# First product of a conditioned residual pair without its normalisers, with five buffers for the second weight

**Profiler page.** The page is one execution under the profiler, slowest core; times in us unless marked ns, Lnnn a source line. Parts: engine busy times, 40 slices in busy tenths (PEclk is TensorE's granted clock), DMA queues, the critical chain, the costliest instruction groups (busy, mean ns, idle before and its releaser), DMA issues.

```text
span 325.9 us, 3742 instructions
## 1 busy us (share of the span) xinstructions
PE 310.5 (95%) x1466; PEld 240.0 (74%) x1466; DVE 131.6 (40%) x217; ACT 135.5 (42%) x206; POOL 23.9 (7%) x41
## 2 busy tenths in 40 slices
PE   8979987968999899999999999999999999999995
PEld 7845543534688788888888888888888888888883
DVE  2777422111566535434452562714181309231300
ACT  4633313004284636445464374524451436233421
POOL 2460000000041010010010010001000000000000
PEclk9999998999999999999999999999999999999999
DMA  6914779698004146456636645511551156105313
GB/s 199 408 45 143 264 264 361 233 332 333 6 2 129 64 149 206 173 184 193 202 157 205 211 135 189 194 64 64 195 193 64 41 186 226 64 7 189 129 66 129
DMA packets 13441, 53.78 MB, mean 165 GB/s; under 512 B 2016, under 2 KB 2016, under 8 KB 11248
## 3 DMA queue, kind: packets, MB, share of 16 engines
q1 hardware_dynamic: 8816, 36.76, 34.2%
q10 hardware_dynamic: 4608, 16.78, 12.7%
HBM read 36.76 MB, written 16.78 MB: 164 GB/s over the span
## 4 chain that ended last, share of the span: by engine, by line
PE 84%; DMA 10%; DVE 4%; issue 1%; ACT 0%; SPq 0%; DVEq 0%
PE tile L750 54%; PE tile L646 11%; PE aux L673 10%; DMA stream<-in_w2u 8%; PE acc L628 4%; PE aux L663 2%; DMA w1s<-in_w1n 2%; DVE qs L561 1%; PE aux L599 1%; DVE rtmp L443 1%; DVE rtmp L446 1%; PE aux L711 1%; DVE rs L451 0%; DVE lns L493 0%; PE tile L592 0%
## 5 line engine op out<-in xcount | busy, mean ns | idle before, releaser
L750 PE MATMUL tile<-xs,qs 128*128 128x512 f32 x768 | 177.5, 389 | 0.8 <-DVE qs L561 0.8
L750 PEld LDWEIGHTS tile<-xs,qs 128*128 128x128 f32 x768 | 144.1, 188 | 31.1 <-DVE qs L561 1.3
L351 ACT ACTIVATE stream<-tile,dts 128x512 f32<-128x512 f32 x64 | 44.0, 688 | 77.1 <-PE tile L750 77.1
L518 DVE TENSOR_TENSOR xs<-xr,xs 128x1024 fp32r<-128x1024 f32 x32 | 38.9, 1225 | 66.8 <-ACT xs L304 66.2
L646 PE MATMUL tile<-rs,w0s 128*128 128x512 f32 x240 | 59.9, 400 | 0.0
L646 PEld LDWEIGHTS tile<-rs,w0s 128*128 128x128 f32 x240 | 44.4, 190 | 19.1 <-issue 10.1
L261 ACT CAST rs<-rtmp 128x512 fp32r<-128x512 f32 x32 | 19.8, 623 | 47.4 <-PE tile L646 31.1
L451 DVE TENSOR_TENSOR rs<-rtmp,rs 128x512 fp32r<-128x512 f32 x32 | 21.9, 688 | 40.2 <-ACT rs L261 39.9
L304 ACT CAST xs<-xr 128x1024 fp32r<-128x1024 f32 x32 | 33.2, 1050 | 5.1 <-ACT stream L351 5.1
L673 PE MATMUL aux<-rs,w0s 128*128 128x512 f32 x144 | 34.9, 391 | 0.0
L673 PEld LDWEIGHTS aux<-rs,w0s 128*128 128x128 f32 x144 | 26.8, 188 | 6.1 <-DVE rs L451 0.6
(11 more groups left out here) (92 smaller groups left out, 96.1 us busy)
## 6 DMA issues: line engine op xcount, KB each, us to landing
stream<-in_w2u SPq DMA_DIRECT2D x16, 1024.0 KB, 4.8
xr<-in_xT SPq DMA_DIRECT2D x32, 512.0 KB, 3.8
out<-stream ACTq DMA_DIRECT2D x32, 512.0 KB, 2.9
w1s<-in_w1n SPq DMA_DIRECT2D x4, 256.0 KB, 4.5
base<-in_w0T SPq DMA_DIRECT2D x4, 256.0 KB, 6.0
base<-in_wm SPq DMA_DIRECT2D x1, 1024.0 KB, 7.0
base<-in_b2q SPq DMA_DIRECT2D x1, 32.0 KB, 6.8
cond<-in_condT SPq DMA_DIRECT2D x1, 16.0 KB, 1.7
```

The lines of the kernel that those rows point to most:

```text
L351: nc.scalar.activation(pairs[:, m % 4, o % 2], tiles[n % BANKS][:], ACT.Copy, scale=dts[:, b, o:o + 1]).then_inc(bank_free, 1)
L518: nc.vector.tensor_tensor(xs[:, h, 1, 2 * cp:2 * cp + 2, :], xr[:, cp], xs[:, h, 0, 2 * cp:2 * cp + 2, :].bitcast(F32), ALU.subtract).then ...
L750: last = nc.tensor.matmul(tiles[n % BANKS][:], qs[:, b % 2, u, cc, cols], xs[:, h, v, cc], start=cc == 0 and (u, v) == (0, 0), stop=cc == ...
```

**Starting point.**

| what | us |
|---|---|
| median of 3 timed runs | 332.81 |
| lowest and highest of them | 328.89 and 514.44 |
| the profiled execution's own time | 327.92 |
| its span, first to last instruction | 325.9 |
| TensorE busy (share of the span) | 310.5 (95%) |
| ScalarE busy | 135.5 (42%) |
| VectorE busy | 131.6 (40%) |
| GpSimd busy | 23.9 (7%) |

**Task.**

```python
# layer 0: base matrix plus a rank-8 matrix per batch, made by a small net
ae = layernorm(cond) * ln_g + ln_b
h = gelu(ae @ w1 + b1)
xw = h @ w2 + b2                        # (8, 8192): x_a and x_b, each (8, 512, 8)
layer = base_layer + einsum('bdr,bkr->bdk', x_a, x_b)
x = x + (x + einsum('btc,bco->bto', x, layer))
# layer 1: modulated weight with a norm per output column
ys = cond / sqrt(512)
d = rsqrt((ys * ys) @ (weight * weight) + 1e-8)
x = x + einsum('bsi,io->bso', x * ys[:, None, :], weight) * d[:, None, :]
```

**Change tried.**

1. The first base product (b = 0) is made without the normalisers: R_0 is only diag(ys) W1 (`r_scale` returns early), so it needs `cond`, W1 and W0 alone. Its part with diag(1/d) is added later: `fix_first` computes (2I + W0) diag(1/d_0) for each block from an untransposed copy of W0 (`w0n`, 1 MB more to load, into the room of `w0raw`) and from `spare`, a bank in which four products with ones spread 1/d over all partitions.
2. The narrow products and transposes for the norms and for the hidden net move from before the first product, or behind its first step, into it (`first_base` and `early`). The dummy products go from 29 to 13.
3. W0 transposed, `prm` and `b2q` are issued by ScalarE's queue, ahead of its table load.
4. The second weight has five buffers (four in `stream`, now twice as large, and `xr`, in which x is loaded later). Unit u is loaded when unit u-5 has been read. The units stand behind other steps: 2, 3, 3, 3, 3, 1 and 1, between b 1, kc 0 and b 3, kc 2.
5. Evictions and casts on ScalarE, and the builds of R_1 to R_4 on VectorE, are reordered; the chain behind unit 15 runs beside b 3, kc 3 and b 4. All four rank tiles of b = 0 stand behind step 2 of b 4, in banks of their own, and wait for `fix_first`. The first main tile waits for the low parts one by one.
6. Results have eight pair buffers instead of four, and the last pair is stored in two halves.

The core of the diff:

```diff
-W2_AFTER = {(0, 1): 1, (0, 2): 1, (0, 3): 1, (1, 0): 1, (1, 1): 1, (1, 2): 2, (1, 3): 2,
-            (2, 0): 2, (2, 1): 2, (2, 2): 2, (2, 3): 1}
...
+STREAMS = 5
+PAIRS = 8
+W2_AFTER = {(1, 0): 2, (1, 2): 3, (2, 0): 3, (2, 2): 3, (3, 0): 3, (3, 1): 1, (3, 2): 1}
...
-        stream = sb("stream", [P, 2, KC, D])
...
+        w0nat = base[:, 4]
...
+        streams = [stream[:, i] for i in range(4)] + [xr[:].rearrange("p c k n -> p (c k) n")]
+        ab, ct, c_part = stream[:, 0, 0], stream[0:64, 0, 1], stream[0:64, 0, 2]
...
+        spare = ctx.enter_context(nc.psum_tensor("spare", [P, D], F32))
...
+        def rank_bank(b, cc):
+
+            return (aux[0], aux[1], spare, acc2)[cc] if b == 0 else aux[cc % 2]
...
             def load_w2(unit):
-                if unit >= 2:
-                    sp.wait_ge(acc2_steps, 1 + unit - 1)
-                sp.dma_start(stream[:, unit % 2], w2u[unit]).then_inc(w2_loaded[unit % 2], 16)
+                at = unit % STREAMS
+                if unit >= STREAMS:
+                    sp.wait_ge(acc2_steps, 1 + unit - STREAMS + 1)
+                sp.dma_start(streams[at], w2u[unit]).then_inc(w2_loaded[at], 16)
...
+                else:
+                    sp.wait_ge(acc2_steps, 1 + UNITS - 1)
...
-            for kc in range(KC):
-                sp.dma_start(w0raw[:, kc], w0T[:, kc]).then_inc(w0_loaded[kc], 16)
-            for i, column in enumerate((b1c, lngc, lnbc)):
-                sp.dma_start(prm[:, i], column).then_inc(prm_loaded, 16)
...
-            sp.dma_start(b2s, b2q).then_inc(b2_loaded, 16)
...
+            sp.wait_ge(w0_lo, KC)
+            sp.dma_start(w0nat, w0n).then_inc(w0n_loaded, 16)
...
+            for kc in range(2):
+                nc.scalar.dma_start(w0raw[:, kc], w0T[:, kc]).then_inc(w0_loaded[kc], 16)
+            for i, column in enumerate((b1c, lngc, lnbc)):
+                nc.scalar.dma_start(prm[:, i], column).then_inc(prm_loaded, 16)
+            for kc in range(2, KC):
+                nc.scalar.dma_start(w0raw[:, kc], w0T[:, kc]).then_inc(w0_loaded[kc], 16)
+            nc.scalar.dma_start(b2s, b2q).then_inc(b2_loaded, 16)
...
+            w0_high(0)
+            r_high(0, 0)
+            act.wait_ge(ln_step, 5)
+            nc.scalar.activation(lns[:, 12, 0:B], lns[:, 2, 0:B], ACT.Sqrt).then_inc(ln_root, 1)
+            w1_square(0)
+            w0_high(1)
+            r_high(0, 1)
+            w1_square(1)
+            w1_square(2)
+            w0_high(2)
+            r_high(0, 2)
+            w1_square(3)
+            w0_high(3)
+            r_high(0, 3)
+            act.wait_ge(d2_done, 1)
+            nc.scalar.copy(d2_rows, aux[1][:, 0:P]).then_inc(d2_copied, 1)
+            act.wait_ge(d_step, 1)
+            nc.scalar.activation(lns[:, 4], lns[:, 3], ACT.Sqrt).then_inc(d_root, 1)
+            nc.scalar.activation(lns[:, 15, 0:1], ones[:, 0:1], ACT.Gelu)
+            act.wait_ge(h_done, 1)
+            nc.scalar.copy(h_rows, aux[1][:, P:2 * P]).then_inc(h_copied, 1)
+            r_high(1, 0)
+            r_high(1, 1)
+            act.wait_ge(z_ready, 1)
+            nc.scalar.activation(lns[:, 15], lns[:, 11], ACT.Gelu).then_inc(h_ready, 1)
+            r_high(1, 2)
+            evacuate_base(0)
+            r_high(1, 3)
+            for b in (1, 2):
                 for kc in range(KC - 1):
                     r_high(b + 1, kc)
                 evacuate_base(b)
                 r_high(b + 1, KC - 1)
...
-            for b in range(3):
-                base_step(b)
+            for kc in range(KC - 1):
+                r_high(4, kc)
...
-            r_high(4, 0)
+            evacuate_base(3)
+            r_high(4, 3)
             act.wait_ge(c_done, 1)
             nc.scalar.copy(c_part, aux[1][64:128, :]).then_inc(c_halved, 1)
+            x_high(0, 0, 0)
+            act.wait_ge(c_step, 1)
+            nc.scalar.copy(csp[0:64, :], ct).then_inc(c_hi, 1)
             squared_rows(asq, 0, acc2, 1)
             squared_rows(asq, 1, aux[0], 2)
-            act.wait_ge(c_step, 1)
-            nc.scalar.copy(csp[0:64, :], ct).then_inc(c_hi, 1)
-            nc.scalar.copy(csp[64:128, :], ct).then_inc(c_hi, 1)
-            r_high(4, 1)
-            r_high(4, 2)
-            evacuate_base(3)
-            r_high(4, 3)
             squared_rows(csq, 0, acc2, 3)
             squared_rows(csq, 1, aux[0], 4)
-            x_high(0, 0, 0)
...
+                alone = m == B * KC - 1
+                if o % 2 == 1 or alone:
+                    part = slice(o % 2, o % 2 + 1) if alone else slice(0, 2)
                     act.wait_ge(bank_free, n + 1)
-                    nc.scalar.dma_start(out[b, h, o // 2], pairs[:, m % 4]).then_inc(stored[m % 4], 16)
+                    nc.scalar.dma_start(out[b, h, o // 2, :, part],
+                                        pairs[:, m % PAIRS, part]).then_inc(stored[m % PAIRS], 16)
...
+                if b == 0:
+                    scaled.then_inc(r_eyed, 1)
+                    return
+                scaled.then_inc(r_scaled, 1)
+                dve.wait_ge(r_scaled, n - KC + 1)
...
+            dve.wait_ge(consts_ready, 1)
+            add_two(0)
+            dve.wait_ge(w1_loaded[0], 16)
+            r_scale(0, 0)
             dve.wait_ge(sum_done, 3)
             step(nc.vector.tensor_scalar(row(2, B), aux[0][:, 64:64 + B], 1.0 / D, LN_EPS, ALU.mult, ALU.add))
+            r_low(0, 0)
+            add_two(1)
+            dve.wait_ge(w1_loaded[1], 16)
+            r_scale(0, 1)
...
+            r_low(0, 1)
+            add_two(2)
+            dve.wait_ge(w1_loaded[2], 16)
+            r_scale(0, 2)
+            dve.wait_ge(prm_loaded, 48)
+            step(nc.vector.tensor_tensor(by_chunk(8), by_chunk(1), over_chunks(0), ALU.mult))
...
+                                    ALU.add).then_inc(ae_ready, 1)
+            r_low(0, 2)
+            add_two(3)
+            dve.wait_ge(w1_loaded[3], 16)
+            r_scale(0, 3)
+            r_low(0, 3)
...
+            r_scale(1, 0)
+            r_scale(1, 1)
+            r_low(1, 0)
+            for kc in range(KC):
+                nc.vector.tensor_scalar(d_spread[:, kc], ident[:], dinv[:, 0, kc:kc + 1], None,
+                                        ALU.mult).then_inc(spread_ready, 1)
+            r_scale(1, 2)
+            r_low(1, 1)
...
-            for b in range(1, 4):
-                r_build(b)
+            r_scale(1, 3)
+            r_low(1, 2)
+            r_low(1, 3)
+            r_build(2)
+            r_build(3)
+            r_scale(4, 0)
+            r_scale(4, 1)
+            r_low(4, 0)
+            r_scale(4, 2)
+            r_low(4, 1)
+            r_scale(4, 3)
+
+            def fix_first(cc):
+
+                dve.wait_ge(w0n_loaded, 16)
+                blk = w0nat[:, cc, cc * P:(cc + 1) * P]
+                nc.vector.scalar_tensor_tensor(blk, ident[:], 2.0, blk, ALU.mult, ALU.add).then_inc(first_fixed, 1)
+                dve.wait_ge(first_fixed, 3 * cc + 1)
+                dve.wait_ge(spread_done, 1)
+                nc.vector.tensor_tensor(w0nat[:, cc], spare[:], w0nat[:, cc], ALU.mult).then_inc(first_fixed, 1)
+                dve.wait_ge(first_fixed, 3 * cc + 2)
+                dve.wait_ge(bank_free, cc + 1)
+                nc.vector.tensor_tensor(base[:, 0, cc], base[:, 0, cc], w0nat[:, cc], ALU.add).then_inc(first_fixed, 1)
...
+            r_low(4, 2)
...
-            r_scale(4, 1)
-            r_low(4, 0)
+            fix_first(0)
+            fix_first(1)
+            r_low(4, 3)
...
-            dve.wait_ge(c_hi, 2)
+            x_low(0, 0, 0)
+            dve.wait_ge(c_hi, 1)
             nc.vector.tensor_tensor(csp[64:128, :], ct, csp[0:64, :].bitcast(F32), ALU.subtract).then_inc(c_lo, 1)
-            r_scale(4, 2)
-            r_low(4, 1)
-            r_scale(4, 3)
-            r_low(4, 2)
-            r_low(4, 3)
-            x_low(0, 0, 0)
+            fix_first(2)
+            fix_first(3)
             x_low(0, 0, 1)
...
-            for cc in range(KC):
-                p_sum(0, cc)
-            for cc in range(KC):
-                q_low(0, cc)
+            p_sum(0, 0)
+            p_sum(0, 1)
+            q_low(0, 0)
+            p_sum(0, 2)
+            q_low(0, 1)
+            p_sum(0, 3)
+            q_low(0, 2)
+            q_low(0, 3)
...
-            warm_up(2)
-            pe.wait_ge(ysq_ready, 1)
-            narrow(0, ysq, w1sq, ready=w1sq_ready).then_inc(d2_done, 1)
-            warm_up(2)
-            pe.wait_ge(d2_copied, 1)
-            pe.wait_ge(consts_ready, 1)
-            nc.tensor.transpose(aux[0][:, P:2 * P], d2_rows, ident[:]).then_inc(d2_turned, 1)
-            warm_up(16)
+            warm_up(4)
...
+            def first_base(between):
+                for kc in range(KC):
+                    for u, v in ((0, 0), (0, 1), (1, 0)):
+                        if (u, v) == (0, 0):
+                            pe.wait_ge(w0_hi, kc + 1)
+                            pe.wait_ge(r_hi, kc + 1)
```

(57 more changed lines are left out.)

131 lines of the change are left out of this document (42 added, 89 removed).

**Forecast.** TensorE was taken as the bound, so the question was how much earlier the main product starts. Terms summed to -10.05 there and -10.65 with the tail: 317.3 from the profiled 327.92, given as 317.5, range 310 to 325.

**After the run.** The edit saved 2.9% of the run time.

The changed kernel takes 321.44 us (median of 4 runs, 319.99 to 322.6) where the kernel before takes 331.98 (median of 3 runs, 328.89 to 332.81): a ratio of 0.9705, with a 95% interval of 0.9631 to 0.9779. The change is faster, by 3%. The profiled execution took 320.93 us, its span is 318.9, against 327.92 and 325.9. I had said 317.5, with a range of 310 to 325: right in sign and inside the range, 3.9 us too low; against the 317.3 that the sum gave for the profiled execution it is 3.6.

What follows compares the result with a forecast made beforehand.

Steps and rivals of the forecast that it cites:

- Point 1: Head of the kernel: first base product starts 8.0 us earlier, first matmul at 7.6 us against 15.64.
- Point 2: Inside the first base product: 1.3 us added by the work moved into it; w0T in time, product ends at 21.5.
- Rival A: Head loads: w0T lands late, sharing engines with wm and w2, moving everything behind by about 8; 325 us, chance 0.12.
- Point 3: Step b 1, kc 0: new 3.2 us wait for the first product's bank, its eviction standing behind the Gelu.
- Point 4: w2 stretch: 7.3 us of waits and 0.9 of switching go, visits fall from 11 to 7, last unit ends at 74.6.
- Point 5: Last w2 unit to main product: 22.4 us, with PE idle 2.9 before the main product and 0.6 within.
- Point 6: Granted clock at two new idles of about 3 us: neither drops 0, both 3.0, taken 1.5 us.
- Point 7: Behind the last eviction: 0.6 us saved because the last store becomes 256 KB instead of 512.

Runs made afterwards that it cites:

- the run beside it: The changed kernel run again unchanged, as the base of the follow-up runs, also its second profiled execution: 321.75 us.
- the kernel with all mendings: Changed kernel with w2 held back until w0T landed, first product's eviction before the Gelu, fix_first in R_3's build, bank 0 evicted before the last q casts: 309.78 us.
- `fix_first` early: Changed kernel with fix_first moved from VectorE's chain behind unit 15 into its build of R_3, w0n loaded before w2 unit 5: 317.69 us.
- two buffers: Changed kernel with two w2 buffers instead of five, units in eleven visits of ones and twos: 331.75 us.

**Why the prediction was right, and where it was off.**

**Point 1, the start: right.** The first matmul is at 7.57 us, predicted 7.6. ScalarE's table load starts at 4.90 behind the eight issues, predicted 5.0.

**Point 2, the first product: the step that failed.** The sentence "issued by 4 they land by 10, and DVE asks for them at 11 and 13" was wrong: they landed at 13.9 and 17.1. The product ended at 24.1, not 21.5: 2.6 us. Rival A had the sharing of the engines, priced at 8 for the case that all 8.4 MB go first; at most a third of it came true. I had dismissed it because the chunks sit in a queue of their own. The turns by packet between queues, which the Trainium skill, "DMA: Bandwidth & Descriptors" (Queues, rings and completion order), states, the trace shows: 194 packets of one queue and 184 of the other. What I made of them, half the bandwidth, was wrong: the other queue's packets are four times as large, so `w0T` got 0.32 of 1.70 MB, and the three `prm` loads ahead of the last chunks had turns of their own. Holding w2 back made the product end at 23.0: 1.1 us earlier than here, and 1.8 earlier than in the run beside it.

The 1.5 that are left against 21.5 are a second term that point 2 lacked: 0.4 of them are waits for VectorE's low parts, and most of the rest is TensorE's own. I charged 0.23 for each change to w2 but nothing for the changes between the first product and what now stands in it; in the kernel with all mendings eight matmuls there take 1.98 us (15.23 to 17.21) where 8 x 0.227 is 1.82, and four take 1.09 (17.30 to 18.39) where 0.91 is.

**Point 3, the bank wait: right.** 3.74 us, predicted 3.2, and for the reason given; moving the eviction took it to 0.74.

**Point 4, w2: right.** No wait is left, and seven visits. The last unit ends at 77.9, predicted 74.6; the shift at the first unit was already 4.8 (34.58 against 29.8), of it 2.6 from point 2, 0.5 from point 3 and 1.6 from the clock. 1.5 came back here: I charged 1.00 for each unit, but units that follow each other take 0.86 (1.85 for two, 2.71 for three), and one switch less lies between.

**Point 5: right.** 22.5 us from the last unit to the main product, predicted 22.4; idles 2.16 and 0.8 for 2.9 and 0.6. The reason was named too: the bank's eviction behind the fourth cast.

**Point 6, the clock: the bound, not the value.** I took one drop for two idles. Both dropped: 1.6 us in the first tile of the main product, and 1.6 at the bank wait (2.4 in the second profiled execution, where the step took 5.34). I had used the 2.13 us idle of before as a sign that such an idle can pass. At the same place of the kernel before with five buffers, an idle of 2.14 brought the longest low stretch of the study.

**Point 7, the tail: right**, 0.6.

Together: +2.6 for the first product (loads and changes within it), +0.5 for the bank wait, +1.7 for the second drop and the sizes of both, -1.5 for the units: +3.3, where the profiled execution lies 3.6 above 317.3.

One thing stood in the sum and I did not read it out. Its terms fall in two heaps. The w2 ones are -7.3, -0.9 and -1.5; all that belongs to the early first product and its repair is -8.0, -2.1, -1.05, +1.3, +3.2, +1.3, +2.9, +0.6 and +1.5, which is -0.35. The two pairs of runs with and without five buffers show just that: a head that starts 8 us earlier and wins nothing, because each us is handed to the next wait.

What stays open: why idles of 2.13 us (kernel before), 1.75 (`fix_first` early) and 2.15 (two buffers) brought no drop, while 2.14 and 2.16 did. What TensorE did before them tells a part: it was busy all the time from 10 to 18 us in the kernel before, but only 1.38, 1.76 and 1.20 of each 2 us from 12 to 18 in the one with five buffers, where the drop came. It does not tell all: before the main product the changed kernel and the one with two buffers have nearly the same busy times (1.86, 1.62, 1.60, 2.00 and 1.95, 1.53, 1.68, 2.00 of each 2 us), and only the first dropped.

**What to carry to other kernels.**

Price the parts of a change in separate heaps and look at each sum: a part that comes out at nothing is a list of waits to mend, and here mending four of them took 12 us more. When work is moved forward, read the list of each engine behind it for a wait that now stands ahead of something ready (an eviction behind a Gelu, an eviction behind two casts). For an early load, count the packets ahead of it in its own queue, tiny loads included, and look how large the packets of the other queue are, one of which goes between each two of its own.

**What the hardware showed that I had not expected.**

- Two queues of DMA issues took turns by packet and not by byte: 194 packets (1.38 MB) beside 184 (0.32 MB), and 220 (1.64 MB) beside 221 (0.00 MB). So 2 KB took 11.82 us and 256 KB took 13.31 us beside the 8 KB packets of the other queue, against 4.7 to 5.1 us for the same 2 KB in the kernel before, where all loads stood in one queue.
- In the head of the changed kernel, the four operations of VectorE with two inputs that started while GpSimd made a low part of W0 took 1.29 to 1.36 us, until about its end or 0.55 us past it. Two are low parts of R, which take 0.69 elsewhere. One is of 128x32 (L517, 1.29 us); in the run with `prm` behind `w0T` it came when GpSimd was idle and took 0.19. No edit was made for this.
- Idles of TensorE of 2.14, 2.16 and 3.74 us were each followed by a stretch at a granted clock of 0.50, the lower level of 1.2 GHz, the last two between full 128-column products; with dummy products in them none was. The Trainium skill, "TensorE: Matmul & The Clock Gate" (HAM oscillation, how this bites in real kernels), ties such drops to waits for loads between thin products. Here neither is needed: both waits of the changed kernel were for ScalarE.
- The time of one kernel goes with its mean granted clock from run to run (320.33 us at 0.995, 322.3 at 0.984), and the six runs of the kernel with all mendings, at 0.998 to 1.00, lie within 0.2 us.
